# Third layer's attention as 32 units with single-bank jobs between scores and values

**Profiler page.** One profiled execution on the slowest core, in us unless ns is written; L12 is line 12 of the kernel. 1 busy time (PEld: TensorE's weight loads), 2 busy tenths in 40 slices (PEclk: granted clock), 3 DMA queues, 4 the chain that ended last, 5 costly groups with the idle time before them and its releaser, 6 DMA issues. The chain is left out here.

```text
span 1531.5 us, 20640 instructions
## 1 busy us (share of the span) xinstructions
PE 1152.3 (75%) x7534; PEld 741.3 (48%) x7534; DVE 855.8 (56%) x1709; ACT 531.7 (35%) x944; POOL 208.7 (14%) x181
## 2 busy tenths in 40 slices
PE   6888764898188669606599889859976878459997
PEld 5444433565144345303345545535543444259996
DVE  4566666264756464784645446451055775747774
ACT  0654322232247543772222323322215430203331
POOL 0000000475100000000012112100000000015662
PEclk9789975799599779857787999969978997559999
DMA  5000018122300000000000000010000000324552
GB/s 187 1 1 1 2 42 343 50 81 60 83 0 2 1 1 0 1 0 0 16 1 1 0 0 0 0 55 22 0 1 0 2 1 1 97 90 141 150 149 50
DMA packets 21834, 62.59 MB, mean 41 GB/s; under 512 B 3816, under 2 KB 14151, under 8 KB 19024
## 3 DMA queue, kind: packets, MB, share of 16 engines
q1 hardware_dynamic: 13248, 44.33, 8.6%
q0 software_dynamic: 7584, 12.99, 3.6%
q10 hardware_dynamic: 912, 4.06, 0.8%
HBM read 50.83 MB, written 11.98 MB: 41 GB/s over the span
## 5 line engine op out<-in xcount | busy, mean ns | idle before, releaser
L3019 PE MATMUL ps<-gate_act,downT 128*128 128x384 f32 x96 | 33.1, 509 | 65.5 <-DVE gate_act L3189 65.5
L1461 DVE RECIPROCAL recip<-ps 128x96 f32<-128x96 f32 x64 | 48.3, 755 | 57.2 <-PE ps L1394 54.6
L342 PE MATMUL ps<-con,xn 96*128 96x96 f32 x192 | 32.6, 370 | 58.5 <-DVE xn L410 58.5
L2909 POOL DMA_INDIRECT rows_in<-rows,row_source x24 | 40.4, 1682 | 261.3 <-DVEq L2246 211.5
L375 DVE TENSOR_TENSOR h<-ps,h 96x256 f32<-96x256 f32 x96 | 37.3, 393 | 67.0 <-PE ps L334 67.0
L2841 ACT ACTIVATE gelu_out<-ps 128x768 f32<-128x768 f32 x32 | 26.1, 815 | 138.0 <-PE ps L257 126.8
L1367 PE MATMUL ps<-wide,stat 64*96 64x384 f32 x256 | 63.8, 579 | 12.6 <-ACT wide L1575 10.0
L699 PEld LDWEIGHTS ps<-vals,weights 96*96 96x96 f32 x512 | 54.5, 189 | 29.3 <-DVEq L925 15.1
L3011 PE MATMUL ps<-xT,yT 128*128 128x384 f32 x192 | 63.9, 496 | 4.5 <-DVE xT L3114 4.5
L2709 POOL DMA_INDIRECT xT<-rows,source x31 | 33.5, 1080 | 241.2 <-DVEq L2675 230.1
L699 PE MATMUL ps<-vals,weights 96*96 96x64 f32 x512 | 58.7, 277 | 7.5 <-DVEq L925 7.4
(11 more groups left out here) (381 smaller groups left out, 2837.5 us busy)
## 6 DMA issues: line engine op xcount, KB each, us to landing
w_raw<-in_moe SPq DMA_DIRECT2D x16, 1024.0 KB, 5.8
expert_raw<-in_moe SPq DMA_DIRECT2D x8, 768.0 KB, 7.7
late_w<-in_att SPq DMA_DIRECT2D x1, 3072.0 KB, 26.2
rows_back<-made SPq DMA_DIRECT2D x8, 384.0 KB, 7.7
raw_w<-in_raw SPq DMA_DIRECT2D x1, 2304.0 KB, 16.9
expert_w<-in_moe SPq DMA_DIRECT2D x1, 2048.0 KB, 7.9
patches<-in_patches ACTq DMA_DIRECT2D x2, 768.0 KB, 8.2
patches<-in_patches SPq DMA_DIRECT2D x2, 768.0 KB, 16.4
```

The source lines that it names most:

```text
L342: last = nc.tensor.transpose(forth[i % RING][:, m, :], xn[:, i % XN, m * P:(m + 1) * P], ident[0:SEQ, 0:SEQ])
L1461: nc.vector.reciprocal(recip[:, :], made[:, 1, :])
L3019: last = nc.tensor.matmul(ps[:, 2 * c + m, 0:CT], downT[:, k, m * P:(m + 1) * P], gate[:, k, c * CT:(c + 1) * CT], start=k == 0, stop=k == ...
```

**Timings so far.**

| | before |
|---|---|
| median of three runs | 1533.56 us |
| profiled execution, its own time | 1533.35 us |
| its span | 1531.5 us |
| TensorE busy, whole span | 1152.3 us (75%) |
| VectorE busy, whole span | 855.8 us (56%) |
| ScalarE busy, whole span | 531.7 us (35%) |
| GpSimd busy, whole span | 208.7 us (14%) |
| mean granted clock of TensorE | 0.831 |

**Task.**

```python
q = (x @ Wq + bq).reshape(B, S, H, key_dim).transpose(0, 2, 1, 3)
k = ((x @ Wk + bk) * scaling).reshape(B, S, H, key_dim).transpose(0, 2, 1, 3)
v = x @ Wv + bv
g = x @ Wg + bg
qr = q * cos + _rotate_every_two(q) * sin
kr = k * cos + _rotate_every_two(k) * sin
vr = v.reshape(B, S, H, head_dim).transpose(0, 2, 1, 3)
qk = jnp.einsum('bhsd,bhtd->bhst', qr, kr) * mask
denom = jnp.clip(jnp.abs(jax.lax.stop_gradient(qk).sum(-1, keepdims=True)), 1.0, None)
qk = qk / denom
out = jnp.einsum('bhst,bhtd->bhsd', qk, vr).transpose(0, 2, 1, 3)
mu = out.mean(-1, keepdims=True)
var = ((out - mu) ** 2).mean(-1, keepdims=True)
out = (out - mu) / jnp.sqrt(var + 1e-05)
out = out.reshape(B, S, H * head_dim)
out = jax.nn.silu(g) * out
return out @ Wo + bo
```

**Patch.** The third layer no longer uses the looped function. A new function without a loop runs 32 units over all four chunks, values two steps behind the scores. The first chunk's projections stand ahead of the units, each as a job of one bank; all further projections, swaps, gates, turns back and out projections are single-bank jobs on a ring of two banks, placed by a table between the scores and the values of a step. Each of the two halves of the sums has a bank of its own and is copied after its unit. The queries are widened by ScalarE for a whole chunk, tokens are read in place, and the value tile is cleared by GpSimd. The core of the diff:

```diff
-def attention(nc, core, ctx, layer):
...
+def retention(nc, core, ctx):
...
+    UNITS = DK * IMAGES
+    PER = UNITS // CHUNKS
+    LAG = 2
+    WB = 3
+    VC = HEADS * (HV + 1) - (HV + 1) + WINDOW
...
+    raw = sb("raw", [P, 2, DK, CT])
+    rot = sb("rot", [P, DK, CT])
+    stat = sb("stat", [P, 2, DK, CT])
+    wide = sb("wide", [P, 2, DK, QUAD, CT])
+    HELD = 6
...
+    sums = [ps[0:R, 5 + m, :].rearrange("p (n w) -> p n w", w=WINDOW) for m in range(DK)]
+    ring = [4, 7]
+    by_step = {s: [] for s in range(UNITS + 8)}
+    for c in range(CHUNKS):
+        if c + 1 < CHUNKS:
+            for at, found in {0: [("q", 0), ("q", 1)], 1: [("k", 0), ("k", 1)], 2: [("sq", 0), ("sq", 1), ("v", 0)],
+                              3: [("sk", 0), ("sk", 1), ("v", 1)], 4: [("v", 2), ("g", 0)], 6: [("v", 3)],
+                              7: [("g", 1), ("g", 2)], 9: [("g", 3)]}.items():
+                by_step[c * PER + at] += [(name, m, c + 1) for name, m in found]
+        for i in range(G):
+            by_step[c * PER + 2 * i + 6].append(("back", i, c))
+        by_step[c * PER + PER + 5] += [("out", m, c) for m in range(DK)]
+    head_jobs = [(name, m, 0) for name in ("q", "k", "sq", "sk") for m in range(DK)]
+    head_jobs += [(name, m, 0) for name in ("v", "g") for m in range(G)]
+    head_bank = {(name, m): at + m for name, at in (("q", 0), ("k", 2), ("sq", 4), ("sk", 6), ("v", 0), ("g", 4))
+                 for m in range(G if name in "vg" else DK)}
+    loop_jobs = [job for s in sorted(by_step) for job in by_step[s]]
+    number = {job: j for j, job in enumerate(head_jobs + loop_jobs)}
+    place_of = {job: j for j, job in enumerate(loop_jobs)}
+    steps = max(s for s in by_step if by_step[s]) + 1
...
+    def bank(job):
+        return ps[:, ring[place_of[job] % len(ring)] if job in place_of else head_bank[job[:2]], :]
+    def done(eng, signal, count):
+        eng.wait_ge(signal.sem, signal.value(0, count))
+    def let_go(eng, job):
+        if job in place_of:
+            eng.sem_inc(S.bank_free[place_of[job] % len(ring)].sem, 1)
...
+            def claim(job):
+                name, m, c = job
+                if job in place_of:
+                    j, n = place_of[job], len(ring)
+                    if j >= n:
+                        done(pe, S.bank_free[j % n], j // n)
+                    else:
+                        done(pe, S.g_ready, (1, G)[j])
+                elif name == "v":
+                    done(pe, raw_taken, m + 1)
+                elif name == "g":
+                    done(pe, swap_taken, m + 1)
+            def features(job):
+                name, m, c = job
+                claim(job)
+                w = weight(core, f"{name}2", DK)
+                for k in range(DK):
+                    last = nc.tensor.matmul(bank(job)[:, 0:CT], w[:, k, m * P:(m + 1) * P], S.xT[:, k, tokens(c)],
+                                            start=k == 0, stop=k == DK - 1)
+                last.then_inc(S.projected.sem, 1)
...
+            def turn_back(job):
+                _, i, c = job
+                claim(job)
+                done(pe, gated, G * c + i + 1)
...
+            def unit_scores(u):
+                c, m = u // PER, u % DK
+                if u < 2:
+                    done(pe, S.vals_ready, 2 * (u + 1))
+                if u % PER == 0:
+                    done(pe, k_turned, c + 1)
+                    done(pe, q_wide, DK * (c + 1))
+                if u >= 2:
+                    done(pe, S.weights_ready, u - 1)
+                for b in range(2):
+                    half = slice(b * (P // 2), (b + 1) * (P // 2))
+                    last = nc.tensor.matmul(scores[u % 2][0:R, b, :, :], stat[half, c % 2, m, image(u)],
+                                            wide[half, c % 2, m, :, image(u)], start=True, stop=True)
+                last.then_inc(S.scored.sem, 1)
+            def unit_values(u):
+                c, m, i = u // PER, u % DK, u % PER // DK
+                done(pe, S.weights_ready, u + 1)
+                if u < 2:
+                    done(pe, S.g_ready, u + 2)
+                if u % PER == 0:
+                    done(pe, S.vals_ready, G * (c + 1))
+                if u >= 2:
+                    done(pe, sums_copied, u - 1)
+                for n in range(HALF):
+                    at = (m * HALF + n) * (HV + 1)
+                    last = nc.tensor.matmul(sums[m][:, n, :], weights[:, u % WB, n, :], vals[:, u // DK % HELD, at:at + WINDOW],
+                                            start=True, stop=True)
+                last.then_inc(S.sums_ready.sem, 1)
...
+            for job in head_jobs:
+                makers[job[0]](job)
+            for s in range(steps):
+                if s < UNITS:
+                    unit_scores(s)
+                for job in by_step[s]:
+                    makers[job[0]](job)
+                if LAG <= s < UNITS + LAG:
+                    unit_values(s - LAG)
...
+            def swap(job):
+                name, m, c = job
+                n = "qk".index(name[1])
+                done(dve, S.projected, number[job] + 1)
+                if n == 1:
+                    done(dve, q_turned, c + 1)
+                elif c >= 1:
+                    done(dve, k_turned, c)
+                nc.vector.tensor_tensor(rot[:, m, :].rearrange("p (g s) -> p g s", s=SEQ),
+                                        bank(job)[:, 0:CT].rearrange("p (g s) -> p g s", s=SEQ),
+                                        col(core, "sin").unsqueeze(1).broadcast_to([P, G, SEQ]), ALU.mult)
+                dve.drain()
+                dve.sem_inc(swap_taken.sem, 1)
+                let_go(dve, job)
+                if m == DK - 1:
+                    turn(c, n)
+            def turn(c, n):
+                x = raw[:, n, :, :]
+                table = col(core, "cos").unsqueeze(1).broadcast_to([P, DK * G, SEQ])
+                every = x.rearrange("p m (g s) -> p (m g) s", s=SEQ)
+                nc.vector.tensor_tensor(every, every, table, ALU.mult)
+                dve.drain()
+                if n == 0:
+                    nc.vector.tensor_tensor(x, x, rot[:, :, :], ALU.add).then_inc(q_turned.sem, 1)
+                else:
+                    if c >= 2:
+                        done(dve, S.scored, PER * (c - 1))
+                    nc.vector.tensor_tensor(stat[:, c % 2], x, rot[:, :, :], ALU.add).then_inc(k_turned.sem, 1)
...
+            def unit_mask(u):
+                m = u % DK
+                done(dve, S.scored, u + 1)
+                if u >= WB:
+                    done(dve, S.sums_ready, u - WB + 1)
+                at = m * HALF * SEQ
+                mask = S.decay[:, at:at + HALF * SEQ].rearrange("p (b n s) -> p b n s", b=2, s=SEQ)
+                nc.vector.scalar_tensor_tensor(weights[:, u % WB].rearrange("p (b n) r -> p b n r", b=2), scores[u % 2][0:R], HD ** -0.5,
+                                               mask, ALU.mult, ALU.mult)
+                dve.drain()
+                dve.sem_inc(S.weights_ready.sem, 1)
...
+            dve.sem_inc(S.pads_ready.sem, 1)
+            for job in head_jobs:
+                if job[0] in takers:
+                    takers[job[0]](job)
+            for s in range(steps):
+                if s < UNITS:
+                    unit_mask(s)
+                if s >= 4 and s % 2 == 0 and s // 2 - 2 < IMAGES:
+                    variance(s // 2 - 2)
+                if s >= 5 and s % 2 == 1 and s // 2 - 2 < IMAGES:
+                    normalise(s // 2 - 2)
+                for job in by_step[s]:
+                    if job[0] in takers:
+                        takers[job[0]](job)
...
+            def widen(c, m):
+                done(act, q_turned, c + 1)
+                if c >= 2:
+                    done(act, S.scored, PER * (c - 1))
+                for j in range(QUAD):
+                    last = nc.scalar.activation(wide[:, c % 2, m, j, :], raw[:, 0, m, :], ACT.Copy, scale=headmask[:, j:j + 1])
+                last.then_inc(q_wide.sem, 1)
+            def copy_sums(u):
+                i, m = u // DK, u % DK
+                done(act, S.sums_ready, u + 1)
+                if m == 0 and i >= 2:
+                    done(act, S.norm_ready, i - 1)
+                nc.scalar.activation(raw_sums[:, i % 2, m * HALF:(m + 1) * HALF, :], sums[m][:, :, 0:HV + 1], ACT.Copy)
+                nc.scalar.drain()
+                act.sem_inc(sums_copied.sem, 1)
...
+            for s in range(steps):
+                c, at = divmod(s, PER)
+                if c < CHUNKS and at == 3:
+                    load_table(nc, core, ACT.Silu)
+                    done(act, S.g_ready, G * (c + 1))
+                    nc.scalar.activation(silu[:, c % 2], silu[:, c % 2], ACT.Silu).then_inc(S.silu_ready.sem, 1)
+                    load_table(nc, core, ACT.Sqrt)
+                for job in by_step[s]:
+                    if job[0] in takers:
+                        takers[job[0]](job)
```

(311 more changed lines are left out.)

399 lines of the change are left out of this document (37 added, 362 removed).

**After the run.** Change in run time: -1.8%.

The kernel after takes 1505.1 us (median of four runs, 1501.1 to 1506.14) where the kernel before takes 1532.86 on the same chip: ratio 0.982, 95% interval 0.980 to 0.984. That is 28 us less. The profiled execution took 1504.3 us, its span 1502.5.

What follows compares the result with a forecast made beforehand. The stage was taken as bound by TensorE: head to 781, 175 us of matmuls, 15 of bank stalls and 10 of paced units and norm end near 981 instead of 1010.5; less some lower clock, 1507 us, range 1497 to 1524.

Steps and rivals of the forecast that it cites:

- the head: Start of the stage, its first projections ahead of the units: forecast to run from 757 to 781.
- filling TensorE's gaps: Next chunk's jobs between scores and values fill TensorE's gaps in the stage; no separate size given.
- dense projections beside the first units bring the clock back: First chunk's units: projections beside them should lift the granted 0.50; a unit's values take 2.82 us there, 1.57 at full clock.
- The term for the two banks: In steps with swaps VectorE does mask, norm and turn before emptying the bank: 5 us stall a chunk, 15 in all.
- The term for paced units and the last norm: Units that VectorE paces and the last image's norm were to cost 10 us.
- The term for lower clock: A few us of lower clock in the stage, taken off the gain, leaving 26 us less.
- The matmuls at full clock: After the head: three chunks' projections 66, scores and values 79, turning back 9, out projection 21: 175 us.
- Start of q and k without the centring: Start of the stage: q and k no longer wait for VectorE's clearing and centring, a wait of 8.15 us before.
- The way to the other side: Two-bank stalls drop the clock to 0.50, thin units keep it there: about 1548 us; slower by over 0.2% had chance 0.07.

Runs made afterwards that it cites:

- the old one with two waits moved: Kernel before, with ScalarE's first widening ahead of the silus and TensorE's wait for the centring moved from q to the first values' projection: 1510.41 us, ratio 0.987.
- two variants: Kernel after with the second chunk's jobs in one burst at the first chunk's last step, 1510.01 us; kernel after with TensorE waiting for the centring again, 1505.26 us.
- the variant with one burst: Kernel after, with the second chunk's projections, swaps and gates all in the last step of the first chunk: 1510.01 us, ratio 0.987.

**Why the prediction was right, and where its reasons were not.**

The forecast was 1507 us, 26 less; measured were 1505.1, 28 less, with the head 24 us long as forecast (24.4) and the rest of the stage 203.5, its own few us of low clock included (202.0).

**The main cause of the measured gain** is that TensorE no longer stands waiting at two places in front of the first units. In the kernel before it sat 2.43 us ahead of the first scores, because ScalarE widened the queries only behind the gates' silus; within the next 2.2 us the granted clock fell from 1.00 to 0.50, the 1.2 GHz level, and the first chunk's units took 31.6 us where the second chunk's took 20.4. Moving that one widening ahead in the kernel before, and nothing else, cut the gap to 1.00 us, kept the clock at 1.00 and took 17.1 us out of the stage, 1.7 of them by chance. In the new kernel ScalarE has finished its widening 8 us before the first scores, the silus come behind them, and there is no gap. Letting q and k start without the centring as well made it 20.8 of the 27.8 us in the old kernel. Of the other 7.0 us, 2.8 lie in the head, where the old kernel still waits for the copy of the tokens (1.79 us) and ahead of the first scores (0.99 us); 4.2 are what the new order earns behind the head. So filling TensorE's gaps, on which the forecast built its sum, earned the smaller part.

**The step that failed: dense projections beside the first units bring the clock back.** They need not. With all of the next chunk's projections taken out from between the new kernel's first units, these still ran at 1.00 for 12 us, as no gap came ahead of them. The forecast saw that the engine was busy at 0.50 but not what had come before the fall; the row of the first scores named it: 2.43 us idle, released by ScalarE's widening.

**The term for the two banks** (15 us of stall) was too large: the projections waited 8.8 us for VectorE.

**The term for paced units and the last norm** (10 us) was about right: turning back waited 11.0 us for GpSimd, 10.4 of it in the last chunk.

**The term for lower clock** (a few us, 3.5 by the sum) was far too small. Four stretches after the change ran at the low clock, each behind a wait of 2.3 to 2.9 us. Set against their twins at full clock (values 2.71 us against 1.50, scores 1.60 against 0.89, the last out projection 7.56 against 5.43) they cost some 13 us. The matmuls at full clock, 175 us in the forecast, were about 168 (202.0 less 20.5 of waits and 13 of low clock), which hid that: the forecast added durations of scores and values (0.89 and 1.57 us), but these overlap in the trace, where a unit takes some 2.25 us from start to start, 7 us less over 32 units. So the sum was right because two errors met: a cost put too high in work and stalls, and one put too low in clock.

**Start of q and k without the centring** was right: making TensorE wait for it again in the new kernel lengthened the head by 6.4 us.

**The way to the other side** (stalls drop the clock and thin units keep it low, 1548 us) did happen in part. In the new kernel two of the four falls came behind waits for the two banks (2.64 and 2.31 us). With every chunk's projections in one burst, the waits for GpSimd dropped the clock in the middle chunks, and the stage took 20.6 us more than after. Between the units the projections shorten such stretches: in the second chunk 14 us passed from the wait to the out projection in which the clock rose, against 3.3 us in the new kernel, where a v projection came first. In the traces of this stage a dense projection (of q or k, of v, or the out projection) stood at each rise; the units alone did not raise the clock in the 31.6 us of the kernel before.

The Trainium skill, page "TensorE: Matmul & The Clock Gate", section "What's actually happening", says that the clock has a low default and a high level that activity releases. This case's trace agrees on two levels (values 2.82 against 1.57 us).

**What to carry to other kernels.**

When a stretch runs busy at half clock, look at the wait just ahead of the fall before adding work to fill it: here one widening that stood too late on ScalarE was worth 17 us. Try the single moves that a restructuring contains on the old kernel; they tell what the new structure itself earns. And a structure that needs interleaving to hide its own waits (20.6 us here inside the new function, 4 to 7 us against the old one with two waits moved) should be judged against the old kernel, not against itself with a part undone.

**What the runs showed of the hardware.**

The first chunk's thin matmuls kept the clock that they had once the first scores were through: the same units ran 31.6 us at 0.52, busy 99% of the time, and 20.4 us at 1.00, busy 87%.

Nearly equal waits did not always end alike. Behind the wait of 2.32 us in the third chunk the clock fell in two profiled executions of the new kernel and held in two variants that have the same rows there, 3.2 us apart for the chunk. Behind the wait of 2.64 us in the second chunk it fell in the new kernel (3.46 us for the v projection) and held in the variant with one burst (1.96). And once it fell without any such wait: in the old kernel with the two waits moved, in the last chunk's units, no wait in the 11 us ahead was longer than 0.84 us. So most waits of 2 to 3 us in these traces were followed by a fall, but not all, and one fall had no such wait ahead of it; what decided there stays open. The v projection behind the third chunk's wait, in the new kernel and in the variant with one burst, and the values at the fall without a long wait:

```profile
899.09 2.44 PE L581 MATMUL ps<-late_w,xT 128*96 128x512 f32 x4 [2.31 <-DVEq L661]
899.45 1.96 PE L582 MATMUL ps<-late_w,xT 128*96 128x512 f32 x4 [2.32 <-DVEq L662]
975.61 2.45 PE L700 MATMUL ps<-vals,weights 96*96 96x64 f32 x16 [0.35 <-DVEq L928]
```

The Trainium skill, page "TensorE: Matmul & The Clock Gate", section "What's actually happening", says that the point at which the clock is released to its high level varies from run to run. It says this of the rise; the rows above show that the fall varies too.
